# Per-graph expert products on the column halves of TensorE, with expert weights fetched per graph

### Which function is being tuned?

```python
def _L1_ffn_ref(x, Wg, bg, We, be):          # x: 128 graphs x 64 nodes x 256
    scores = jax.nn.softmax(jnp.mean(x, axis=1) @ Wg + bg, axis=-1)
    idx = jnp.argmax(scores, axis=-1)
    gate = jnp.take_along_axis(scores, idx[:, None], axis=-1)
    W_sel = We[idx]                          # We: 16 x 256 x 256
    b_sel = be[idx]
    y = jnp.einsum('bsd,bdo->bso', x, W_sel) + b_sel[:, None, :]
    return gate[:, :, None] * y

x = x + _L0_gnn_ref(_layernorm(x), ...)
x = x + _L0_ffn_ref(_layernorm(x), ...)      # two experts of 8 for each node
x = x + _L1_gnn_ref(_layernorm(x), ...)      # three layers: adj @ (x @ W) + b
x = x + _L1_ffn_ref(_layernorm(x), ...)
```

### Which lines change?

Each graph's 64 columns are now multiplied by themselves, into the 64 rows of PSUM that belong to the graph (rows 0 to 63 or 64 to 127), and the products of the two graphs of a tile alternate in the instruction stream. The operand n3T is a plain copy of the transposed tile, in two slots, and its zeroed form is gone. The weights of the chosen experts come from HBM: SyncE reads each choice into a register and loads 256 KB for each graph, 2 MB for a group, into one of two slots. The expert products and the sum that ends a group move one group later (g - 2 instead of g - 1), and TensorE does them ahead of the third layer's products and inside them. x1 has a buffer of its own, refilled once the first half of the sum has read it. On VectorE both halves of that sum, with their statistics, come before the second layer's bias and the gate; the gate's result is taken after the third layer's bias.

```diff
-        n3z = c(GT * KD * 2 * P, "p (j k g n) -> p j k g n", j=GT, k=KD, g=2)
+        n3T = c(2 * GT * KD * P, "p (s j k n) -> p s j k n", s=2, j=GT, k=KD)
-        we_sb = c(E1 * KD * D)
+        we_sb = c(2 * GT * 2 * KD * D, "p (s j b k n) -> p s j b k n", s=2, j=GT, b=2, k=KD)
+        x1_sb = sb("x1_sb", [P, GT, D])
...
             def load_c(g):
-                wait(sp, x3_done, g.n - 1)
-                sp.dma_start(x2[:, g.slot], tokens4(x1_dram, g.n)).then_inc(x2_in[g.slot], 16)
+                wait(sp, half_sum, g.n)
+                sp.dma_start(x1_sb[:, :, :], tokens4(x1_dram, g.n)).then_inc(x1_in, 16)
...
+            def load_we(g):
+                sp.wait_ge(expert_ready, g.n + 1)
+                sp.sem_inc(sp_held, 1)
+                wait(sp, out_mm, 2 * (g.n - 1))
+                sp.sem_inc(sp_held, 1)
+                for j in range(GT):
+                    for b in range(2):
+                        e = sp.value_load(expert[b * NODES:b * NODES + 1, g.slot, j:j + 1], min_val=0, max_val=E1 - 1)
+                        sp.dma_start(we_sb[:, g.slot, j, b], we[ds(e, 1), :, :].rearrange("e (k p) n -> p (e k) n", p=P)
+                                     ).then_inc(we_in[g.slot], 16)
...
                     if prev:
-                        store_out(At(h, par, -1))
+                        load_we(At(h, par, -1))
+                    if prev2:
+                        store_out(At(h, par, -2))
...
-                for b in range(2):
-                    ins = act.activation(
-                        n3z[:, 2 * pair:2 * pair + 2, :, b, b * NODES:(b + 1) * NODES],
-                        bank[4 + pair].rearrange("p (j k n) -> p j k n", j=2, k=KD)
-                        [:, :, :, b * NODES:(b + 1) * NODES], ACT.Copy)
-                ins.then_inc(n3z_ready, 1)
+                act.activation(n3T[:, g.slot, 2 * pair:2 * pair + 2].rearrange("p j k n -> p (j k n)"),
+                               bank[4 + pair][:, :], ACT.Copy).then_inc(n3T_ready, 1)
...
             def graph_expert(g, pair):
 
-                pe.wait_ge(expert_ready, g.n + 1)
+                pe.wait_ge(we_in[g.slot], 16 * 2 * GT * (g.used + 1))
+                pe.wait_ge(n3T_ready, 2 * g.n + pair + 1)
                 wait(pe, ysum_done, 2 * (g.n - 1) + pair + 1)
-                pe.sem_inc(pe_held, 1)
                 for j in range(2):
-                    for b in range(2):
-                        e = pe.value_load(expert[b * NODES:b * NODES + 1, g.slot, 2 * pair + j:2 * pair + j + 1],
-                                          min_val=0, max_val=E1 - 1)
-                        for k in range(KD):
-                            mm = pe.matmul(bank[6 + pair][:, j * D:(j + 1) * D], n3z[:, 2 * pair + j, k, b],
-                                           we_sb[:, ds(e * (KD * D) + k * D, D)],
-                                           start=(b == 0 and k == 0), stop=(b == 1 and k == KD - 1))
+                    for k in range(KD):
+                        for b in range(2):
+                            rows = slice(b * NODES, (b + 1) * NODES)
+                            mm = pe.matmul(bank[6 + pair][rows, j * D:(j + 1) * D],
+                                           n3T[:, g.slot, 2 * pair + j, k, rows], we_sb[:, g.slot, 2 * pair + j, b, k],
+                                           start=(k == 0), stop=(k == KD - 1))
                 mm.then_inc(out_mm, 1)
...
                     if prev:
                         graph_logits(gp)
+                    if prev2:
+                        graph_expert(gpp, 0)
                     if cur:
                         times_adj(g, 2)
                         times_w(g, 2, (0,))
                     if prev:
                         spread_gate(gp)
+                    if prev2:
+                        graph_expert(gpp, 1)
                     if cur:
                         times_w(g, 2, (1,))
-                    if prev:
-                        graph_expert(gp, 0)
-                        graph_expert(gp, 1)
...
-            def stage_c(nxt, cur, prev):
+            def stage_c(nxt, cur, prev, prev2):
                 def body(h, par):
-                    g1, g, gp = (At(h, par, d) for d in (1, 0, -1))
+                    g1, g, gp, gpp = (At(h, par, d) for d in (1, 0, -1, -2))
                     if cur:
                         add_bias(g, 0)
                     if nxt:
                         add_x2(g1, 0)
                     if prev:
                         graph_sum(gp)
+                    if nxt:
+                        add_x2(g1, 1)
                     if cur:
                         add_bias(g, 1)
+                    if nxt:
+                        stats_x2(g1)
                     if prev:
                         graph_gate(gp)
-                    if nxt:
-                        add_x2(g1, 1)
+                    if cur:
+                        add_bias(g, 2)
                     if prev:
                         take_gate(gp)
-                    elif nxt:
-                        stats_x2(g1)
-                    if cur:
-                        add_bias(g, 2)
-                    if nxt and prev:
-                        stats_x2(g1)
+                    if prev2:
+                        finish(gpp)
                     if cur:
                         add_x3(g)
                         stats_x3(g)
-                    if prev:
-                        finish(gp)
```

More of the change, by code:

```diff
@@ L345, in program @@
         ys_out = [sem(f"ys_out{s}") for s in range(2)]
-        we_in = sem("we_in")
-        n3z_zeroed = sem("n3z_zeroed")
-        x2_in = [sem(f"x2_in{s}") for s in range(2)]
+        we_in = [sem(f"we_in{s}") for s in range(2)]
+        x1_in = sem("x1_in")
         adjc_in = [sem(f"adjc_in{s}") for s in range(2)]
@@ L372, in program @@
         n3T_mm = sem("n3T_mm")
-        n3z_ready = sem("n3z_ready")
+        n3T_ready = sem("n3T_ready")
         m_done = sem("m_done")
@@ L522, in _ @@
                 sp.wait_ge(x1_n1_out[g % XS], 32 * (g // XS + 1))
+            load_c(At(0, 0))
             for par in range(2):
-                load_c(At(0, par))
                 load_adj_c(At(0, par))
[L527 to L538, removed]
+            looped(sp, FI + 5, ITEMS - 1, stage_f)
             straight(ITEMS - 1, ITEMS, stage_f)
@@ L546, in store_out, with stage_c @@
                 sp.dma_start(tokens4(out, g.n), outc).then_inc(out_out, 16)
-            def stage_c(nxt2, nxt, prev):
+            def load_we(g):
[8 more added lines that the diff above has]
+                                     ).then_inc(we_in[g.slot], 16)
+            def stage_c(nxt2, nxt, prev, prev2):
                 def body(h, par):
@@ L554, in body @@
                     if prev:
-                        store_out(At(h, par, -1))
-                return body
[L558 to L562, removed]
+                        load_we(At(h, par, -1))
+                    if prev2:
+                        store_out(At(h, par, -2))
+                return body
+            load_c(At(0, 1))
+            straight(0, 1, stage_c(True, False, False, False))
+            straight(1, 2, stage_c(True, True, True, False))
+            straight(2, 4, stage_c(True, True, True, True))
+            looped(sp, 4, GROUPS - 2, stage_c(True, True, True, True))
+            straight(GROUPS - 2, GROUPS - 1, stage_c(False, True, True, True))
+            straight(GROUPS - 1, GROUPS + 1, stage_c(False, False, True, True))
+            straight(GROUPS + 1, GROUPS + 2, stage_c(False, False, False, True))
             sp.wait_ge(out_out, 16 * GROUPS)
@@ L739, in body @@
                         gather_y(At(h, par, 2))
+                    if nxt:
+                        norm2(At(h, par, 1))
                     if prev:
                         gather_be(At(h, par, -1))
-                    if nxt:
-                        norm2(At(h, par, 1))
                     if cur:
@@ L753, in _ @@
             pool.wait_ge(w_ready, LOADS)
-            pool.memset(n3z.rearrange("p j k g n -> p (j k g n)"), 0.0).then_inc(n3z_zeroed, 1)
             pool.wait_ge(y_placed, 1)
@@ L927, in copy_n3T @@
                 act.wait_ge(n3T_mm, 2 * g.n + pair + 1)
-                wait(act, out_mm, 2 * (g.n - 1) + pair + 1)
-                wait(act, m_done, g.n)
-                for b in range(2):
-                    ins = act.activation(
-                        n3z[:, 2 * pair:2 * pair + 2, :, b, b * NODES:(b + 1) * NODES],
-                        bank[4 + pair].rearrange("p (j k n) -> p j k n", j=2, k=KD)
-                        [:, :, :, b * NODES:(b + 1) * NODES], ACT.Copy)
-                ins.then_inc(n3z_ready, 1)
+                wait(act, out_mm, 2 * (g.n - 2) + pair + 1)
+                wait(act, m_done, g.n - 1)
+                act.activation(n3T[:, g.slot, 2 * pair:2 * pair + 2].rearrange("p j k n -> p (j k n)"),
+                               bank[4 + pair][:, :], ACT.Copy).then_inc(n3T_ready, 1)
```

(56 more changed lines are left out.)

### What does the profiler show before the change?

The page is one execution under the profiler, slowest core; times in us unless marked ns, Lnnn a source line. Parts: engine busy times, 40 slices in busy tenths (PEclk is TensorE's granted clock), DMA queues, the critical chain, the costliest instruction groups (busy, mean ns, idle before and its releaser), DMA issues.

```text
span 1434.2 us, 28149 instructions
## 1 busy us (share of the span) xinstructions
PE 1314.6 (92%) x7190; PEld 1065.7 (74%) x7191; DVE 794.6 (55%) x2202; ACT 526.2 (37%) x1116; POOL 634.1 (44%) x777
## 2 busy tenths in 40 slices
PE   7989986997899939999999999976999999999996
PEld 4555544886788838889888888865777877777774
DVE  2688877567444414444444444443666666666664
ACT  4656544531232312332333323323433433443441
POOL 3645685455443773302320330034646646555522
PEclk9999998999999969999999999998999999999998
DMA  9657564455554648544432431122334433333312
GB/s 291 188 175 223 174 220 161 155 181 168 168 173 143 213 153 248 150 137 138 143 99 95 143 99 53 55 72 70 103 83 106 116 86 106 106 95 87 111 33 59
DMA packets 151089, 192.79 MB, mean 134 GB/s; under 512 B 31360, under 2 KB 124288, under 8 KB 151040
## 3 DMA queue, kind: packets, MB, share of 16 engines
q0 software_dynamic: 41728, 100.69, 24.5%
q1 hardware_dynamic: 109312, 91.53, 20.7%
HBM read 129.64 MB, written 62.52 MB: 134 GB/s over the span
## 4 chain that ended last, share of the span: by engine, by line
PE 52%; POOL 4%; issue 3%; DVE 2%; ACT 2%; DMA 1%; DVEq 0%; ACTq 0%; POOLq 0%; SPq 0%
PE bank L1095 25%; PE bank L1185 11%; PE bank L1223 6%; PE bank L1171 5%; PE bank L1119 3%; POOL work L729 2%; PE bank L1087 1%; POOL work L720 1%; ACT work L897 1%; PE bank L1195 1%; ACT xg L922 1%; DVE work L1729 1%; POOL rstd L581 1%; DMA work<-xs_dram 0%; PE bank L1209 0%
## 5 line engine op out<-in xcount | busy, mean ns | idle before, releaser
L861 ACT ACTIVATE hsT_hi<-bank 128x512 fp32r<-128x512 f32 x135 | 80.7, 598 | 375.6 <-PE bank L1119 375.6
L1653 DVE TENSOR_TENSOR work<-bank,work 128x512 f32<-128x512 f32 x135 | 93.3, 691 | 179.7 <-PE bank L1095 89.8
L1095 PE MATMUL bank<-w_hi,xsT_hi 128*128 x540 | 182.9, 420 | 0.0
L1185 PE MATMUL bank<-gw_sb,work 128*128 128x256 f32 x768 | 180.7, 386 | 0.9 <-ACT work L917 0.9
L1095 PE MATMUL bank<-w_lo,xsT_hi 128*128 x540 | 171.5, 400 | 0.0
L1095 PE MATMUL bank<-w_hi,xsT_lo 128*128 x540 | 169.0, 394 | 0.0
L632 POOL DMA_DIRECT2D w_hi<-in_w x48 | 35.6, 756 | 295.9 <-PE bank L1095 293.9
L1185 PEld LDWEIGHTS bank<-gw_sb,work 128*128 128x128 f32 x768 | 141.5, 191 | 18.9 <-ACT work L917 1.1
L720 POOL DMA_INDIRECT work<-ys_dram,slot_now x128 | 125.1, 977 | 47.8 <-issue 34.1
L608 POOL DMA_INDIRECT xs_dram<-xg,slot_now x128 | 126.2, 986 | 39.0 <-issue 33.1
L1223 PE MATMUL bank<-work 128*128 x512 | 137.4, 402 | 4.1 <-issue 2.7
(11 more groups left out here) (186 smaller groups left out, 2336.1 us busy)
## 6 DMA issues: line engine op xcount, KB each, us to landing
work<-in_w POOLq DMA_DIRECT2D x48, 512.0 KB, 4.9
w_hi<-in_w POOLq DMA_DIRECT2D x48, 512.0 KB, 5.7
work<-xs_dram SPq DMA_DIRECT2D x135, 128.0 KB, 2.1
ys_dram<-work SPq DMA_DIRECT2D x135, 128.0 KB, 1.7
work<-in_x SPq DMA_DIRECT2D x16, 512.0 KB, 5.2
x_dram<-work SPq DMA_DIRECT2D x16, 512.0 KB, 3.0
n_dram<-work SPq DMA_DIRECT2D x16, 512.0 KB, 3.7
xg<-n_dram POOLq DMA_DIRECT2D x16, 512.0 KB, 4.7
```

The source lines that it names most:

```text
L861: act.activation(hsT_hi[:, i.slot], bank[0][:, :], ACT.Copy).then_inc(hsT_hi_ready, 1)
L1095: mm = pe.matmul(to, a[:, k * P:(k + 1) * P], w[:, ds(w_columns + k * n, n)], start=(a is hi and w is w_hi and k == 0), stop=(a is lo and ...
L1185: mm = pe.matmul(bank[2 + pair][:, j * D:(j + 1) * D], hT[:, 2 * pair + j, k], gw_sb[:, layer, k], start=(k == 0), stop=(k == KD - 1))
L1653: dve.tensor_tensor(h_sb[:, i.slot], bank[4 + i.slot][:, :], g_sb[:, i.slot], ALU.mult).then_inc(h_done, 1)
```

### How long did it take before?

| | |
|---|---|
| time, median of 3 runs (lowest to highest) | 1437.38 us (1434.12 to 1442.22) |
| the profiled execution's own time | 1435.88 us |
| its span in the trace | 1434.2 us |
| TensorE, products (PE) | 1314.6 us busy, 92% |
| TensorE, weight loads (PEld) | 1065.7 us, 74% |
| VectorE (DVE) | 794.6 us, 55% |
| GpSimd (POOL) | 634.1 us, 44% |
| ScalarE (ACT) | 526.2 us, 37% |
| moved by DMA | 192.79 MB, mean 134 GB/s |

### Faster or slower?

New time over old: 1.0617, so slower.

The changed kernel took 1527.37 us (median of 4 runs, 1520.68 to 1530.68) against 1435.75 us before: 1.0617 times as long, 95% interval 1.0591 to 1.0644. It is 92 us slower; the forecast was 1392 us, 45 us faster. The spans of the two traces differ by 1529.0 - 1434.2 = 94.8 us.

A forecast was written before the change was run, and what follows sets the result against it. TensorE was taken as the bound of the graph stage. 1437 us, less 81 on the experts, plus 30 of waiting for fetches and 6 at the end, gave 1392 us, range 1358 to 1430.

The forecast's parts named there:

- the bound: Graph stage after about 980 us: TensorE, busy 49.03 of 50 us, is the bound; what leaves it shortens the stage.
- the 81 us: Expert products on TensorE: register loads 17 us, idle before them 4 us, and 60 us if column halves overlap.
- The fetch: Eight 256 KB blocks a group before the first expert product: 12.8 us against 10.5 left; 2 us waiting, 30 in all.
- The end: Last 31 us: grow by one fetch without cover, less the shorter expert products, estimated 6 us.
- The halves: Expert products on two column halves run side by side, saving half of the remaining 120 us, 60 us.
- a way to a slower time: Expert products do not overlap, fetches delayed by gathers hold TensorE 2.5 us a group: 1462 us; chance of slower 0.12.

### Why was the prediction wrong?

**The main cause.** The change made a chain between two groups longer and took away the work that covered it. From the end of the third layer's products, the gate (the copy of each graph's choice and weight), the final sum, four bias gathers on GpSimd (5.3 us), the small operations of the norm ahead of the experts (the third) and the normalisation follow one another, 14.3 us until TensorE may transpose, while it has 5.5 us of other products to do. It idles 8.6 to 9.1 us there in a steady group, 135.9 us in all (none in the kernel before), and restarts at a granted clock of 0.50, so that the transposes take 1.96 us instead of 1.04. The period of a group rose from 27.35 to 32.48 us.

**The account.** Idle before the transposes +135.9 us. Slower products behind the gap +21.6 (the transposes 16.6 to 30.6 us, the second and third layers' products with adj 71.9 to 79.5). Waiting for the last weights +15.2. Experts -75.5 (137.4 to 66.0 us busy, and 4.1 us of idle before). Together +97.2 us, beside 94.8 us of difference between the spans of the two traces; smaller rows make up the rest.

**The step that failed: the bound.** The prediction said that TensorE, busy 49 of 50 us, was the bound, so that what leaves it shortens the stage. A busy engine was taken for an engine that sets the pace alone. In the kernel before, the loop from one gate to the next (gathers of the bias, the small operations of the norm ahead of the layers, normalisation, the three layers) already took the whole period of 27.35 us: 11.1 us from the gate's product to the next group's first, in which TensorE waited only 0.34 us because 8.6 us of experts lay there. With the column halves alone put into the old order, fixed weights in SBUF and no fetch, and so all of the 81 us gone that the prediction counted, the 11.1 us stayed 11.1 and TensorE waited 5.2 of them. Behind that wait the granted clock was 0.50, the first layer's products took 3.78 us instead of 2.05, and the kernel took 1470.3 us against 1437.7. So the 81 us were no saving at all in that order: a busy share of 98% hid a loop for which TensorE already had to wait. The Trainium skill says, in "Perfetto Trace Analysis", "Identifying the Most-Contended Engine", to optimise the engine with the highest occupancy first, and to judge the headroom of TensorE by its arithmetic beside its peak and by its weight loads. By its products (49.0 of 50 us) and by its weight loads (38.7, with the next engine at 33.1) that engine was TensorE, and the run with the column halves alone says otherwise for such a loop.

**The wait that was not looked for.** The prediction priced one new wait, for the weights. It did not follow where the final sum was moved to, although the diff shows it: on VectorE the sum now stands behind the gate and ahead of the third norm's statistics, the bias gathers wait for it, and behind the gathers on GpSimd stand that norm's small operations. Moving the small operations ahead of the gathers, with nothing else changed, gave 1503.1 us, and taking the final sum out of that chain too gave 1480.9 us, against 1527.4. With the same products and fetches, half of the loss is gone.

**The fetch.** Forecast: 2 us of waiting a group, 30 us in all. With the chain in place it cost nothing in a steady group: with weights fetched for the first two groups only, and the later groups multiplying by what lay in the slots, the period stayed at 32.5 us and the kernel took 7 us less in all. The fetch was hidden under the longer wait. With the chain shortened it was the next loop: the same removal saved 56 us, 1480.9 to 1424.7. It was mis-sized as well: bandwidth was counted (an estimated 12.8 us), where, with the chain shortened, SyncE's eight register reads and issues in turn took 10.4 us and the landing of the last block 6.3, 17.2 us in all from choice to product with the hand-over between them.

**The end.** Forecast: 6 us more in the last 31 us. From the fifteenth group's transposes to the end, the last 44.5 us of the kernel before, it is 24.1 us more: there neither the chain nor the fetch has cover. With weights fetched for two groups only it was 15.7.

**What held.** The halves do overlap: 66.0 us for the expert products against 60 forecast. The Trainium skill gives up to 2 times for a left operand of at most 64 columns in "TensorEngine Tiling (Array Packing)", "Theoretical Speedup". The trace agrees: 120 us of records at the layers' rate of 235 ns became 60.5 us with the column halves alone. The same page says under "Key Properties" that a change of tiling mode drains TensorE. No run here shows a cost of that: products with adj that follow the halves at once took 2.05 us, as much as behind products on the full array. The prediction had a way to a slower time, no overlap and late fetches; the time did end slower, but not that way.

**What stays open.** Even with the final sum and the small operations moved out of the chain and weights fetched for two groups only, the kernel took 1424.7 us, far from the 1362 us that are left of 1437.4 without the 75.5 us on the experts. TensorE then waits for the norm ahead of the layers and for the one ahead of the experts, up to 2.3 us at a place, but no run took that apart. Nor was the lower clock separated by a run of its own from the gap that it follows; its 21.6 us are read from the rows.

### What carries over to other kernels?

A busy share near 100% says that an engine has hardly a gap, not that its work is the bound: follow the loop from one iteration to the next through the other engines, and compare its length with the period before counting a saving. Work that seems worth removing may be the cover of that loop, and the gap that opens instead can cost twice on TensorE: the 5.2 us gap here cost its idle time, and then a restart at half the granted clock. When a change moves an operation to another place in an in-order queue, read what now stands behind it in that queue, and what it waits for itself: here a sum that four gathers wait for, and four small operations behind the gathers.

### What did the runs show of the hardware?

- With 81 us less work on TensorE and nothing else moved, the kernel became 2.4% slower, and the rows put that down to the clock: after a wait of 5.2 us the granted clock was 0.50 and the next products took 3.78 us instead of 2.05. In the windows that were read it was at 0.50 behind gaps of 4.2 to 9 us; behind gaps of 2.2 to 3.3 us it stayed at 1.00 in some groups and fell to between 0.56 and 0.81 in others.
- float32 products of 64 columns on the two column halves, alternating in the instruction stream, overlap almost in full: in the changed kernel, 16 records in 1.95 us, where 16 records of the layers' products, as wide and on the whole array, took 3.68 us.
- A load whose address comes from a register cost SyncE about 1.3 us of its own time (0.6 for the read, 0.38 for the issue, the rest between them), so eight in turn took 10.4 us, where their 2.1 MB alone had been estimated at 7.8 us.
- A gather of 128 rows took GpSimd about 1.25 us from one issue to the next (the first of four 1.72 us), so four of them held up what stood behind them by 5.3 us.
